# The order of a store and a band load in a queue: a depthwise and dense convolution block

## The diff under test

In each step SyncE now issues the store of the outputs of chunk n - 1 first, and the bands of chunk n + 1 behind it. The waits move with them: SyncE waits for the last eviction of chunk n - 1 (cv_free) before either is issued, and then for that chunk's last convolution (cv_full), which came before it. What is transferred stays as it was.

```diff
@@ sync(sp), step(n, m, s, r, q) @@
                 first_half(0)
+            if not is_step(n, 0):
+                store_out(n - 1, 1 - s)
             if has(n, CHUNKS - 2):
 
                 wait(sp, cv_full, n * CC)
                 load_band(n + 1, 1 - s)
-            if not is_step(n, 0):
-                store_out(n - 1, 1 - s)
             if has(n, CHUNKS - 6):
 
                 sp.wait_ge(xp_ready, (n + 2) * STRIPS)
```

## What the kernel has to compute

```python
def _silu(x): return x * sigmoid(x)

def conv_branch(x, ...):                      # x: group-normalised input
    rep = _silu(_bn(_conv(x, w3, 1), g1, b1, m1, v1) + _bn(_conv(x, w1, 0), g2, b2, m2, v2))
    y = rep + _conv(x, dw7, 3, groups=DIM) + _conv(x, dwk, K // 2, groups=DIM)   # K = 7
    return _silu(_bn(y, g3, b3, m3, v3))

out = x + conv_branch(_gn(x), ...)            # _gn: 32 groups of 8 channels
```

## The kernel as it stood

| | |
|---|---|
| time, median of 3 | 1657.84 us (1656.88 to 1659.95) |
| the profiled execution's own time, its span | 1663.75 us, 1661.9 us |
| PE busy | 1613.5 us (97%) |
| DVE busy | 1507.9 us (91%) |
| ACT busy | 958.7 us (58%) |
| POOL busy | 182.3 us (11%) |
| DMA queue q1, share of 16 engines | 62.2% |
| mean of the eviction at line 673, x256 | 590 ns |

### Profiler output for the unedited kernel

One profiled execution on the slowest core, in us unless ns is written; L12 is line 12 of the kernel. 1 busy time (PEld: TensorE's weight loads), 2 busy tenths in 40 slices (PEclk: granted clock), 3 DMA queues, 4 the chain that ended last, 5 costly groups with the idle time before them and its releaser, 6 DMA issues.

```text
span 1661.9 us, 31393 instructions
## 1 busy us (share of the span) xinstructions
PE 1613.5 (97%) x13233; PEld 1125.9 (68%) x13233; DVE 1507.9 (91%) x2006; ACT 958.7 (58%) x1151; POOL 182.3 (11%) x186
## 2 busy tenths in 40 slices
PE   4999999999998999999999999999999999999997
PEld 4999899999984555555555555555555555555554
DVE  7888788899999999999999999999999999999984
ACT  3677677777775555555455455455455455555543
POOL 2433333335330000000000000000000000000000
PEclk9999999999999999999999999999999999999999
DMA  9899999999884554554554454455454455454443
GB/s 242 281 313 317 268 270 291 282 300 297 225 250 150 191 213 166 186 186 157 176 211 182 175 197 158 169 204 196 162 206 162 156 202 210 157 195 177 157 148 124
DMA packets 130448, 345.06 MB, mean 208 GB/s; under 512 B 22762, under 2 KB 89218, under 8 KB 130306
## 3 DMA queue, kind: packets, MB, share of 16 engines
q1 hardware_dynamic: 130306, 343.04, 62.2%
HBM read 239.97 MB, written 103.04 MB: 206 GB/s over the span
## 4 chain that ended last, share of the span: by engine, by line
PE 89%; DVE 5%; DMA 2%; issue 2%; ACT 2%; POOL 0%; DVEq 0%; POOLq 0%
PE banks L1283 67%; PE banks L574 13%; PE banks L552 9%; DMA depthwise_out<-high 2%; DVE high L825 1%; ACT high L664 1%; DVE low L976 0%; PE banks L534 0%; PE banks L529 0%; DVE bn L780 0%; ACT high L673 0%; DVE high L1482 0%; ACT high L1347 0%; DVE high L1441 0%; DVE high L1518 0%
## 5 line engine op out<-in xcount | busy, mean ns | idle before, releaser
L1283 PE MATMUL banks<-high,low 128*128 128x392 f16 x6912 | 1149.4, 328 | 8.1 <-DVE high L1482 5.1
L1283 PEld LDWEIGHTS banks<-high,low 128*128 128x128 f16 x6912 | 669.1, 97 | 488.1 <-issue 6.1
L1347 ACT ACTIVATE high<-high,bias,scale 128x784 f32<-128x784 f32 (+2 forms) x132 | 138.0, 1094 | 390.4 <-DVE high L1528 384.1
L574 PE MATMUL banks<-high 120*128 120x168 f16 (+3 forms) x4608 | 305.4, 219 | 6.1 <-issue 3.1
L574 PEld LDWEIGHTS banks<-high 120*128 120x128 f16 (+1 forms) x4608 | 299.3, 97 | 10.1 <-issue 3.6
L825 DVE TENSOR_TENSOR high<-banks,high 120x1024 f16<-120x1024 f32 x192 | 234.1, 1220 | 32.2 <-ACT high L664 31.5
L664 ACT CAST high<-banks 120x1024 f16<-120x1024 f32 x192 | 194.1, 1011 | 99.2 <-PE banks L552 99.0
L552 PE MATMUL banks<-turn,mid 128*120 128x128 f32 (+1 forms) x1536 | 208.3, 279 | 9.9 <-DVE high L825 6.2
L1307 ACT CAST high<-high 128x1680 f16<-128x1680 f32 x124 | 154.0, 1242 | 96.6 <-DVE high L1469 81.6
L1482 DVE TENSOR_TENSOR high<-high 128x1680 f16<-128x1680 f32 x124 | 181.5, 1463 | 0.0
L552 PEld LDWEIGHTS banks<-turn,mid 128*120 128x120 f32 (+1 forms) x1536 | 164.8, 136 | 12.2 <-DVE high L825 7.7
(11 more groups left out here) (124 smaller groups left out, 834.8 us busy)
## 6 DMA issues: line engine op xcount, KB each, us to landing
low<-in_x_chunks SPq DMA_DIRECT2D x64, 784.0 KB, 15.9
depthwise_out<-high SPq DMA_DIRECT2D x32, 1568.0 KB, 14.5
high<-depthwise_out SPq DMA_DIRECT2D x64, 784.0 KB, 7.2
high<-in_x SPq DMA_DIRECT2D x64, 784.0 KB, 8.8
out<-high SPq DMA_DIRECT2D x63, 784.0 KB, 3.9
high<-band_vectors SPq DMA_DIRECT2D x64, 450.0 KB, 9.0
low<-in_x SPq DMA_DIRECT2D x16, 1624.0 KB, 7.8
mid<-in_x SPq DMA_DIRECT2D x16, 1624.0 KB, 7.8
```

Source lines behind the costliest of these rows:

```text
L574: last = nc.tensor.matmul(dst, D[s][0:size, zd, c, v, :], band[:, r0:r0 + y1 - y0, 0:SW], start=(v == 0 and j == 0), stop=(v == BLOCKS - 1 ...
L1283: last = nc.tensor.matmul(acc, wt[k][:, zw, ci, dx, c * P:(c + 1) * P], U[h][:, zx, ci, PLACE[k], :, 2 * dx:2 * dx + W], start=(n == 0), s ...
L1347: done = nc.scalar.activation(dst, src, ACT.Silu, bias=bias1[:, c:c + 1], scale=scale1[:, c:c + 1])
```

## Expected

In the depthwise stage TensorE and the single transfer queue were taken as limits side by side. 1657.8 us plus 5 for lost slack and 1 for uneven transfers gave 1664 us, 8 in 10 between 1656 and 1676.

## Measured

Change in run time: +1.2%.

| | before | after |
|---|---|---|
| time, median of 4 | 1658.89 us (1656.88 to 1661.81) | 1678.87 us (1674.14 to 1684.66) |
| the profiled execution's own time, its span | 1663.75 us, 1661.9 us | 1674.14 us, 1672.3 us |
| PE busy in the span | 1613.5 us (97%) | 1613.5 us (96%) |

The changed kernel is slower: the ratio is 1.0125, 95% interval 1.0105 to 1.0144, some 20 us. In the profiled pair the difference is 10.4 us. The other 9.6 us lie in two places: the profiled execution before took 4.9 us more than its kernel's median, and the one after 4.7 us less than its own.

The account below looks back on a forecast made before the run.

Parts of the forecast that it names:

- The direction: Whole kernel: slower at 0.66, within 0.2% at 0.2, faster by over 0.2% at 0.14.
- the first part of the mechanism: Depthwise stage: bands land where the store did, at 15.1 us against 14.1, plus 0.6 us eviction; TensorE 1.6 us late.
- this does not recur 30 times: Depthwise steps: a late step issues its transfers late while the queue works on, so the backlog shrinks until bands fit.
- slack used up once: Depthwise stage: slack the store had and bands lack, two convolutions of 1.8 us each plus 1.6 us: 5 us.
- uneven transfers: Depthwise stage: transfers of uneven length stall single steps, put at 1 us more.
- mostly stay, as waits for bands: Depthwise stage: ScalarE's 8.9 us of store waits mostly remain as waits for bands, the queue's work being the same.
- the sum: Whole kernel: 1657.8 + 5 + 1 = 1664 us, with nothing taken off for the 8.9 us of store waits.

## Looking back

### Why the prediction was wrong

**Main cause.** The bands were put behind a 1.6 MB store in a queue that is nearly always busy. They now land just when TensorE needs them or later, in step after step, and TensorE's matmuls wait 17.4 us for them (0.6 us before). The gain on the other side is small: ScalarE's waits for the store, 8.9 us, are gone, but TensorE had felt only part of them (its waits for ScalarE and VectorE fell from 5.2 to 1.8 us). TensorE's idle time in the stage rose by 10.8 us, and the span of the profiled execution by 10.4 us. The medians are 20.0 us apart, and of the other 9.6 us no trace shows the cause.

**The direction and the first part of the mechanism were right.** It was forecast that the queue works in order, that the bands would land where the store had landed, about 15.1 us after a step's start plus 0.6 us for the eviction, against a need at 14.1 us, and that nothing stands between late bands and TensorE: about 1.6 us late in a step. The chain after the change has 16.2 us from TensorE's last convolution to the landed bands, and a step's work of 14.1 us, so 2.1 us. The Trainium skill, in "DMA: Bandwidth & Descriptors", section "Queues, rings and completion order", has each engine take the descriptors of one queue in ring order; the trace agrees, with the store landing in 11.1 us instead of 14.3 once it went first, and the bands in 12.8 instead of 9.0.

**The step that failed is "this does not recur 30 times".** The loss was taken as slack used up once, 5 us, plus 1 us for uneven transfers, on the ground that a late step issues late while the queue works on, so that the backlog shrinks until the bands fit. Measured were 17.4 us of waits in 21 places, none above 1.6 us. The steps did get longer, from 14.6 to 15.1 us in the mean of 23, but the bands didn't come to fit: in 13 rounds between 91 and 440 us their second half landed 12.5 to 14.7 us after its issue, all but once above 13.2 us. The bands of a chunk can't be issued before TensorE has finished the chunk two before it; so each round of 16.2 us against 14.1 us was too long by some 2 us, and two successive waits shared them (1.12 and 0.68 us in one round). Unevenness wasn't it: between 90 and 430 us the bands landed after 10.5 to 14.7 us, before the change after 5.7 to 15.8. The slack of 5 us was also a little large, as 9.0 us is the median of both halves and TensorE waits for the later one.

Why landing took as long in the longer steps is not settled. Packets were under way all the time (a share of 101.8% between 250 and 400 us, 98.5% before), and the queue moved 277 GB/s instead of 292, which is the same bytes in longer steps and so not a cause by itself. With an additional 0.8 MB in each step the changed order reached 296 GB/s, so the lower rate isn't a property of the order at every load; that it is one at this load isn't excluded.

**The old waits of 8.9 us were to "mostly stay, as waits for bands".** In kind that came about, as no wait of ScalarE for the store is left. But the sum let them cancel in full, and TensorE had felt only part of them: against 16.8 us more of waits for bands stand 3.4 us less of waits for ScalarE and VectorE, and 2.4 us less of stops ahead of the convolutions that the profile puts down to nothing it shows.

**Part of the rest of the 20 us goes with the clock, which the prediction left out.** Two of the four executions after the change took 1674 us with a mean granted clock of 0.997 and 0.996, two 1683 and 1685 us with 0.993 and 0.991. By (1 - clock) x span, an estimate, the slowest lost 15.1 us to the lower level and the fastest 5.0 us, which is the 10 us between them. The slower two have no trace, so it isn't shown that the waits for bands caused it; in the traced one they didn't, with a granted clock of 1.00 between 60 and 520 us and no wait for bands above 1.6 us. Nor is the clock the whole of the spread: the kernel before, over 32 more executions, took 1656.2 to 1676.9 us, and at one and the same mean clock of 0.995 1656.9 to 1665.7. Where single waits were longer, with ScalarE issuing the bands, the loss is in the trace: after a stop of 4.3 us, 18 matmuls took 2.14 us instead of 1.20, and the granted clock of those 10 us was 0.66.

**What the runs rule out.** With the old order and only the later issue (bands waiting for the last eviction) the ratio was 1.0016 (0.9986 to 1.0046), and the bands landed in 8.7 us with one wait for them, of 1.3 us: the later issue isn't the cause. With seven eighths of the second input half left out, 0.7 MB of a step's 4.2 MB, the changed order took 1661.5 us against 1668.5 us in the old order, and its band waits were 4.2 us: with that much room the place behind the store costs little. The 6.9 us between the two aren't explained by it; the old order had a stop of 3.98 us there for which the trace shows no reason. With 0.8 MB more in each step the changed order was ahead, 1746.0 against 1761.9 us, as in the old one ScalarE then waited 80.0 us for stores. So what this change does hangs on the load, and the kernel stood where the old order still fitted and the new one did not.

**A queue of their own didn't help the bands.** It was expected to bring 1650 to 1660 us. Issued by ScalarE beside SyncE's store they landed in 11.7 us, and the kernel took 1686.7 us. The Trainium skill, in "DMA: Bandwidth & Descriptors", section "Issuing engines are not separate DMA queues", has all issuers share the same 16 engines and interleave; this run agrees: the store went back to 14.3 us, the bands gained 1.1 us. Their waits were rarer, 6 instead of 21, and grew to 4.3 us. That the engines move less with the store first, whatever the queue, isn't ruled out by this run: its waits (13.5 us) and its time are what that would give.

### What to carry to other kernels

In a queue that is busy from step to step, order the transfers by how soon and how directly an engine needs them: those without a spare buffer first, those behind a ring of buffers last. The figure to read ahead of such a move is the landing time of each transfer against the time of its need. Where its issue waits for the same engine that needs it one step later, add up the whole round (here eviction, two issues and landing, 16.2 us) and set it against that engine's work in between (14.1 us): what is over comes back round after round, unless the landing itself gets shorter, and that has to be shown and not assumed. Measure at the load that the kernel has, since with a sixth less in the queue the same reordering lost nothing, and with a fifth more it won.

### What the runs showed of the hardware beside that

- TensorE can stop in mid-stream for something that the profile doesn't name: with part of the input loads left out, one stop of 3.98 us lay between matmuls of one accumulation group, put down to "issue". What was waited for isn't shown.
- A transfer's landing time isn't its place alone. With bands on a second queue the rest of the traffic was interleaved with them, and each landed about as late as behind the other: the bands in 11.7 us (12.8 behind the store), the store in 14.3 us (14.3 behind the bands).
- One and the same queue, busy at 98.5% or more in each case, moved between 250 and 400 us 292 GB/s in the old order and 277 in the changed one, and with the additional copies 269 in the old and 296 in the changed one. With part of the input loads left out and the changed order it was busy at 97.2% for 239 GB/s. A busy share near 100% is no measure of what is being moved.
